# Projection of a three-layer block on one core: third bf16 parts shared by Pool and DVE, normalization applied by ACT

## The chip, the cores and the metric

One Trainium2 chip (trn2), one core. The metric is the device time of one execution of the whole program in microseconds; of several runs the median counts.

## The reference, cut to what matters

```python
# x: 4 x 1024 x 256, float32
x = x + 0.5 * ffn(layernorm(x))        # mixture of 16 experts, top 4
x = x + attn(layernorm(x))             # 16 heads of 16, causal
x = x + 0.5 * ffn(layernorm(x))

# layernorm(x) = (x - mean) / sqrt(var + 1e-5), over the last axis
# attn begins with
Q = (x @ WQ + bQ).reshape(b, s, h, dh).transpose(0, 2, 1, 3)
K = (x @ WK + bK).reshape(b, s, h, dh).transpose(0, 2, 1, 3)
V = (x @ WV + bV).reshape(b, s, h, dh).transpose(0, 2, 1, 3)
```

The change touches only the step that computes the layernorm in front of the attention and Q, K and V. It is called the projection here.

## The kernel before, in words

The program runs five blocks one after the other: constants, the first expert layer, the projection (`project`, L1076), the attention and the second expert layer. Between blocks all engines meet: the next one begins when every engine, and every DMA that the block waits for, is through. x stays in SBUF (`x_res`).

**The projection works on 8 chunks of 512 tokens** (chunk c, 0 to 7; 4 tiles of 128 tokens each). For a chunk:

- DVE takes mean and variance of the 4 tiles (`vector_stats`, L119 to L126). Pool takes the power -0.5 (`pool_root`, L135). DVE refines the root in four operations on 128x4 (`vector_rstd`, L140 to L143) and applies it: x minus mean times rstd, one operation of 128x256 for each tile (`vector_apply`, L150), into `xn`, of which there is one buffer.
- PE transposes the tiles (L160) into a ring of two PSUM banks, ACT copies them out (`scalar_copy`, L169) and makes the high half of the whole chunk (`scalar_hi`, L175), DVE makes the low half (`vector_lo`, L180).
- PE multiplies. Q and K come in four pieces of 128 features, i = 0 to 3, each in six matmuls of 512 columns into its own PSUM bank `qk_ps[i]`; V comes in 24 matmuls of 256 columns.
- Each piece of Q and K is cut in three bf16 parts, whose sum is the float32 value. In this text they are **cut(c,i)**: ACT adds the bias and writes the first part (L1160); **rest(c,i)**: DVE takes what is left over, in float32 (L1219); **second(c,i)**: ACT rounds that to the second part (L1152); **third(c,i)**: Pool subtracts the second part from the rest (L1192), both from SBUF.
- **store(c,i)**: SP sends the three parts of the piece (384 KB) to DRAM (L1130). SP does the stores strictly in the order i = 0, 1, 2, 3, each after its third(c,i). In chunks 2 to 5 four loads of 128 KB each stand between two stores of the chunk (`rows.load`, L1072): they fetch the rows for the attention on the first batch, whose tokens are in chunks 0 and 1. 16 stores and 48 loads fall into these four chunks.
- `cut` has one buffer for each i. So cut(c+1,i) on ACT waits until store(c,i) has landed (L1159, `stored[i]`), and rest(c+1,i) on DVE waits until third(c,i) is done.
- DVE adds the bias to V and writes it to `v_res` (`take_values`, L1224, twice for a chunk).

**The order of the work is written out by hand, and each engine keeps to its own.** In chunk c:

- ACT (`take`): cut(c,0), two copies, cut(c,1), two copies, hi, second(c,0), cut(c,2), second(c,1), cut(c,3), second(c,2), second(c,3). The copies and hi belong to chunk c+1.
- DVE (`chunk`): rest(c,0), statistics of c+2, rest(c,1), low half of c+1, rest(c,2), the four small operations and the four applications for c+2, rest(c,3), V twice.
- Pool: root for c+2, then third(c,0) to third(c,3).
- PE (`project_chunk`, `values`): piece 0, transposes of tiles 0 and 1 of c+1, piece 1, transposes of tiles 2 and 3, pieces 2 and 3, V.

The last two chunks have no statistics or applications to do. The block ends when the last store, store(7,3), has landed (L1142). The second expert layer and the first apply their layernorm on ACT already, with one activation for each tile (L523).

Of the kernel before, what the change touches and what calls it, by code (L numbers as in the profile page):

```python
# [28 lines left out]
P = 128  # L29
# [55 lines left out]
class Norm:  # L85
# [3 lines left out]
    def __init__(self, nc, ctx, name):  # L89
# [10 lines left out]
        self.root = sb("root", [P, CHUNK_TILES], F32)  # L100
        self.rstd = sb("rstd", [P, CHUNK_TILES], F32)
        self.fix = sb("fix", [P, CHUNK_TILES], F32)
        self.xn = sb("xn", [P, CHUNK_TILES, D], F32)
# [4 lines left out]
        self.veps_ready = sem("veps_ready")  # L108
        self.root_ready = sem("root_ready")
        self.xn_ready = sem("xn_ready")  # L110
        self.turned_ready = sem("turned_ready")
# [24 lines left out]

    def vector_rstd(self, dve, steps, k):

        dve.wait_ge(self.root_ready, k + 2)
        steps.then(dve.tensor_tensor(self.fix[:, :], self.root[:, :], self.root[:, :], ALU.mult))  # L140
        steps.then(dve.tensor_tensor(self.fix[:, :], self.fix[:, :], self.veps[:, :], ALU.mult))
        steps.then(dve.tensor_scalar(self.fix[:, :], self.fix[:, :], -0.5, 1.5, ALU.mult, ALU.add))
        steps.then(dve.tensor_tensor(self.rstd[:, :], self.root[:, :], self.fix[:, :], ALU.mult))  # L143

        dve.wait_ge(self.xt_ready, k * CHUNK_TILES + 2)

    def vector_apply(self, dve, x_res, c, tiles):

        for j in tiles:
            dve.tensor_scalar(self.xn[:, j, :].rearrange("p (a d) -> p a d", a=1),  # L150
                              x_res[:, bass.ds(c * CHUNK_TILES + j, 1), :],
                              self.mv[:, j, 0:1], self.rstd[:, j:j + 1],
                              ALU.subtract, ALU.mult).then_inc(self.xn_ready, 1)

# [921 lines left out]
def project(nc, norm, x_res, v_res, ident, weights, biases, parts, rows, done_with):  # L1076
# [3 lines left out]
    with ExitStack() as ctx:  # L1080
# [24 lines left out]
        second_ready = sem("second_ready")  # L1105
        third_ready = sem("third_ready")
        stored = [sem(f"stored{i}") for i in range(4)]
# [6 lines left out]
        def _(sp):  # L1114
# [9 lines left out]
            def store(c, load=None):  # L1124

                for i in range(4):
                    if load is not None and i:
                        rows.load(sp, 0, load, range(4 * i - 4, 4 * i))
                    sp.wait_ge(third_ready, c * 4 + i + 5)
                    sp.dma_start(parts[i // 2, :, (i % 2) * P:(i % 2 + 1) * P, bass.ds(c * CHUNK, CHUNK)]  # L1130
                                 .rearrange("r p t -> p r t"), cut[:, i, :, :]).then_inc(stored[i], 16)
# [14 lines left out]
        def _(act):  # L1146
# [6 lines left out]

            def take(c, par, more):

                for i in range(4):
# [10 lines left out]
                    if i:  # L1167
                        second(c, i - 1)
                second(c, 3)

            norm.scalar_start(act)
            for j in range(CHUNK_TILES):
                norm.scalar_copy(act, j, 0)
            norm.scalar_hi(act, 0, 0)
            for i in range(3):
                act.wait_ge(w_loaded[i], 16)
                act.activation(w_hi[:, i, :, :], w_stage[:, i, :, :], ACT.Copy).then_inc(w_hi_ready, 1)
            act.wait_ge(biases_loaded, 16 * bias_loads)
            with act.Fori(0, CHUNKS - 1) as c:
                take(c, (c + 1) % 2, True)  # L1180
            take(CHUNKS - 1, None, False)

        @block.gpsimd
        def _(pool):
            norm.pool_start(pool)
            norm.pool_root(pool, 0)
            norm.pool_root(pool, 1)
            pool.sem_inc(third_ready, 4)

            def third(c, i):  # L1190
                pool.wait_ge(second_ready, c * 4 + i + 1)
                pool.tensor_tensor(cut[:, i, 2, :], rest[:, i, :], cut[:, i, 1, :],  # L1192
                                   ALU.subtract).then_inc(third_ready, 1)

            with pool.Fori(0, CHUNKS - 2) as c:
                norm.pool_root(pool, c + 2)
                for i in range(4):
                    third(c, i)
            for c in (CHUNKS - 2, CHUNKS - 1):
                for i in range(4):  # L1200
                    third(c, i)

        @block.vector
        def _(dve):
# [6 lines left out]

            def apply(k):
                norm.vector_rstd(dve, steps, k)
                norm.vector_apply(dve, x_res, k, range(CHUNK_TILES))

            def rest_of(c, i):
                dve.wait_ge(first_ready, c * 4 + i + 1)
                dve.wait_ge(third_ready, c * 4 + i + 1)
                dve.scalar_tensor_tensor(rest[:, i, :], qk_ps[:, i, :], bias_cols[:, i // 2, i % 2:i % 2 + 1],  # L1219
                                         cut[:, i, 0, :], ALU.add, ALU.subtract).then_inc(rest_ready, 1)  # L1220

            def take_values(c, v):
# [4 lines left out]
                                  ALU.add).then_inc(v_free, 1)  # L1227

            dve.sem_inc(rest_ready, 4)
            stats(0)  # L1230
            apply(0)
            stats(1)
            norm.vector_lo(dve, 0, 0)
            for i in range(3):
                dve.wait_ge(w_hi_ready, i + 1)
                dve.tensor_tensor(w_lo[:, i, :, :], w_stage[:, i, :, :], w_hi[:, i, :, :].bitcast(F32),
                                  ALU.subtract).then_inc(w_lo_ready, 1)
            apply(1)
            per, at = steps.n // 2, steps.n

            def chunk(c, par, split, norms):
# [8 lines left out]
                if norms:  # L1250
                    apply(c + 2)
                rest_of(c, 3)
                take_values(c, 0)
                take_values(c, 1)

            with dve.Fori(0, CHUNKS - 2) as c:
# [688 lines left out]
```

## Time and profile before

| | us |
|---|---|
| median of 3 runs | 1577.11 (1573.95 to 1580.8) |
| the profiled execution, its own time | 1581.26 |
| its span, first to last instruction | 1579.5 |
| busy: PE | 1429.2 (90%) |
| busy: DVE | 1029.0 (65%) |
| busy: ACT | 775.6 (49%) |
| busy: POOL | 636.5 (40%) |

The profile is one execution. Times in its views are microseconds from the start of the span. The shares are means over all five blocks. The projection takes some 7% of the span, from 449 us, when its first instruction runs, to 565 us, when PE begins the attention.

### The profile page before, as it was taken

The numbers are of one execution on the slowest core, as the hardware profiler recorded it, in microseconds if no ns is written. First come the engines' busy times: TensorE is split into PE (matmuls) and PEld (weight loads), VectorE is DVE, ScalarE is ACT, GpSimd is POOL, SyncE is SP. The second block draws the span as 40 slices with busy tenths as digits, with TensorE's granted clock in tenths as the row PEclk, the third lists the DMA queues.
The fourth block names the chain that finished last, engine by engine and source line by source line (L and its number), as shares of the span: only waits on it lengthen the run. The fifth ranks groups of instructions, "written<-read, shape, count | busy, mean of one in ns | idle before, by whom it ended". The sixth has DMA issues, their size and how long they took to land. (4 is left out here: it accounts for less than half of the span.)

```text
span 1579.5 us, 32613 instructions
## 1 busy us (share of the span) xinstructions
PE 1429.2 (90%) x10020; PEld 978.9 (62%) x10020; DVE 1029.0 (65%) x2383; ACT 775.6 (49%) x1316; POOL 636.5 (40%) x676
## 2 busy tenths in 40 slices
PE   4899999999968879999999999999598999999997
PEld 3777888888846623443444344443276778888886
DVE  5675536365779678877788687784267564445557
ACT  4313565555125514665566466567362245655530
POOL 3371433766634460222222122222235406176764
PEclk9899999999979968999999999999879999999999
DMA  7741656887316910432224242200131227488873
GB/s 258 231 191 54 195 184 203 264 244 241 87 58 169 239 62 2 69 54 43 42 42 68 34 64 42 42 2 2 41 96 69 97 64 245 154 264 249 245 224 107
DMA packets 159219, 199.06 MB, mean 126 GB/s; under 512 B 18181, under 2 KB 132441, under 8 KB 159065
## 3 DMA queue, kind: packets, MB, share of 16 engines
q1 hardware_dynamic: 140632, 146.67, 34.9%
q0 software_dynamic: 18432, 50.36, 9.7%
q8 instruction: 95, 1.56, 0.5%
q14 instruction: 60, 0.48, 0.1%
HBM read 105.21 MB, written 91.49 MB: 125 GB/s over the span
## 5 line engine op out<-in xcount | busy, mean ns | idle before, releaser
L1576 ACT ACTIVATE attn_prob<-attn_b_ps 128x1024 f32<-128x1024 f32 (+3 forms) x352 | 304.1, 870 | 219.6 <-PE attn_b_ps L1744 217.7
L1622 DVE TENSOR_REDUCE attn_max_a<-attn_a_ps 128x1 f32<-128x512 f32 (+3 forms) x432 | 279.1, 669 | 72.5 <-PE attn_a_ps L1727 40.5
L475 POOL DMA_INDIRECT xs_dram<-ffn_xn,ffn_index x192 | 189.0, 984 | 229.1 <-DVE ffn_index L745 172.8
L1724 PE MATMUL attn_a_ps<-k_rows,q_rows 96*128 96x512 bf16 (+3 forms) x768 | 250.1, 348 | 21.2 <-DVEq L1614 7.5
L489 POOL DMA_INDIRECT ffn_gathered<-ys_dram,ffn_index x192 | 195.8, 1020 | 92.8 <-issue 56.0
L1520 POOL TENSOR_SCALAR_AFFINE_SELECT attn_prob<-attn_prob 128x512 f32<-128x512 f32 x128 | 81.3, 636 | 363.5 <-ACT attn_prob L1576 360.7
L789 DVE TENSOR_TENSOR ffn_xs_lo<-ffn_xt_ps,ffn_xs_hi 128x512 fp32r<-128x512 f32 x144 | 97.7, 679 | 160.1 <-ACT ffn_xs_hi L561 159.6
L1768 PE MATMUL attn_o_ps<-attn_prob,attn_v_now 128*17 128x256 f32 (+1 forms) x2560 | 187.8, 366 | 0.0
L1744 PE MATMUL attn_b_ps<-q_rows,k_rows 98*128 98x512 bf16 (+3 forms) x768 | 186.2, 330 | 0.3 <-ACT attn_prob L1576 0.3
L1724 PEld LDWEIGHTS attn_a_ps<-k_rows,q_rows 96*128 96x128 bf16 x768 | 75.0, 98 | 180.0 <-DVE attn_max_a L1622 103.2
L186 PE MATMUL ffn_gu_ps<-ffn_w_hi,ffn_xs_hi 128*128 x564 | 170.7, 303 | 2.1 <-DVE ffn_xs_lo L789 2.1
L188 PE MATMUL ffn_gu_ps<-ffn_w_lo,ffn_xs_hi 128*128 x564 | 158.4, 281 | 0.0
L187 PE MATMUL ffn_gu_ps<-ffn_w_hi,ffn_xs_lo 128*128 x564 | 158.1, 280 | 0.0
L991 PE MATMUL ffn_y_ps<-ffn_w_down,ffn_act_t 128*128 x564 | 155.6, 398 | 0.0
L592 ACT ACTIVATE ffn_silu<-ffn_xt_ps 128x512 f32<-128x512 f32 x64 | 38.4, 599 | 195.6 <-PE ffn_xt_ps L188 191.6
L1622 DVE TENSOR_REDUCE attn_max_b<-attn_a_ps 128x1 f32<-128x512 f32 (+3 forms) x176 | 111.4, 642 | 33.4 <-PE attn_a_ps L1727 30.7
L942 PE MATMUL ffn_y_ps<-ffn_w_down,ffn_act_f 128*128 128x256 f32 x512 | 125.0, 385 | 3.6 <-DVE x_res L818 3.6
L818 DVE SCALAR_TENSOR_TENSOR x_res<-ffn_y_ps,ffn_dense_score,x_res 128x256 f32<-128x256 f32 x256 | 111.1, 478 | 15.2 <-PE ffn_y_ps L942 9.8
L586 ACT ACTIVATE ffn_y<-ffn_y_ps 128x512 f32<-128x512 f32 x144 | 84.6, 589 | 70.9 <-PE ffn_y_ps L991 70.6
L942 PEld LDWEIGHTS ffn_y_ps<-ffn_w_down,ffn_act_f 128*128 128x128 f32 x512 | 97.0, 192 | 20.6 <-DVE x_res L818 3.6
L186 PEld LDWEIGHTS ffn_gu_ps<-ffn_w_hi,ffn_xs_hi 128*128 128x128 f32 x564 | 106.6, 189 | 2.9 <-issue 2.8
L808 DVE TENSOR_TENSOR ffn_act_f<-ffn_gu_ps,ffn_silu 128x512 f32<-128x512 f32 x64 | 44.2, 690 | 98.2 <-ACT ffn_silu L592 50.1
(196 smaller groups left out, 2691.7 us busy)
## 6 DMA issues: line engine op xcount, KB each, us to landing
ffn_xs<-xs_dram SPq DMA_DIRECT2D x138, 256.0 KB, 3.4
ys_dram<-ffn_y SPq DMA_DIRECT2D x138, 256.0 KB, 2.5
xs_dram<-ffn_y SPq DMA_DIRECT2D x16, 768.0 KB, 11.7
qk_parts<-proj_cut SPq DMA_DIRECT2D x32, 384.0 KB, 3.1
k_rows<-qk_parts SPq DMA_DIRECT2D x96, 128.0 KB, 4.5
q_rows<-qk_parts SPq DMA_DIRECT2D x96, 128.0 KB, 6.5
ffn_w_stage<-in_L_ffn_w_dram SPq DMA_DIRECT2D x64, 128.0 KB, 2.4
x_res<-in_L_attn_x_dram SPq DMA_DIRECT2D x4, 1024.0 KB, 8.3
```

Source lines behind the costliest of these rows:

```text
L186: pe.matmul(out, a_hi, b_hi, start=first, stop=False)
L187: pe.matmul(out, a_lo, b_hi, start=False, stop=False)
L188: return pe.matmul(out, a_hi, b_lo, start=False, stop=last)
L475: pool.indirect_dma_start(xs_dram[(b + 1) % 2], bass.IndirectOffsetOnAxis(index[:, b, i, k:k + 1], 0), xn[:, b % 2, i, :], None, bounds_ch ...
L489: pool.indirect_dma_start(gathered[:, t % G_RING, k, :], None, ys_dram[b], bass.IndirectOffsetOnAxis(index[:, b, i, k:k + 1], 0), bounds_c ...
L942: ins = pe.matmul(y_ps[:, j, i, :], act_f[:, k % 2, at:at + P], w_down[:, e, :], start=True, stop=True)
L991: ins = pe.matmul(y_ps[:, n % 2, j, :], act_t[:, n % 2, j * P:(j + 1) * P], w_down[:, bass.ds(of[j], 1), :].rearrange("p a d -> p (a d)"), ...
L1576: act.activation(prob[PROB[kt]][:, h:h + heads, prob_at(kt, kt * P):prob_at(kt, S)], b_ps[:, slot, :].rearrange("p (h t) -> p h t", h=head ...
L1622: dve.tensor_reduce(dst, a_ps[:, bank, 0:heads * keys].rearrange("p (h k) -> p h k", h=heads), AX.X, ALU.max).then_inc(a_free, 1)
L1724: ins = pe.matmul(a_ps[:, bank, i * keys:end], q_rows[q][0:SROWS, h0 + i, qt * P:(qt + 1) * P], k_rows[q][0:SROWS, h0 + i, first:first + k ...
L1744: ins = pe.matmul(b_ps[:, slot, at:at + end - begin], k_rows[q][0:depth, h, kt * P:(kt + 1) * P], q_rows[q][0:depth, h, begin:end], start= ...
L1768: ins = pe.matmul(o_ps[32 * h:32 * h + DH + 1, at:end], v_now[:, q, kt, h * (DH + 1):(h + 1) * (DH + 1)], prob[PROB[kt]][:, h, prob_at(kt, ...
```

## The change

Three things are changed, all in the projection.

1. The application of the layernorm moves from DVE to ACT: DVE also computes -mean times rstd (`nmr`, one more operation on 128x4) and signals `rstd_ready`; ACT computes x times rstd plus nmr for each of the four tiles. In chunk c ACT does this for chunk c+2 behind second(c,3), ahead of cut(c+1,0). For chunk 0 it stands ahead of the first copies, for chunk 1 ahead of cut(0,0).
2. third(c,1) and third(c,3) move from Pool to DVE. On DVE third(c,1) stands behind rest(c,3), third(c,3) behind both operations on V. Pool keeps third(c,0) and third(c,2).
3. `third_ready` becomes two semaphores, one for each engine, and SP and rest(c,i) wait on the one that belongs to i.

```diff
-    def vector_rstd(self, dve, steps, k):
+    def vector_rstd(self, dve, steps, k, taken):
 
         dve.wait_ge(self.root_ready, k + 2)
         steps.then(dve.tensor_tensor(self.fix[:, :], self.root[:, :], self.root[:, :], ALU.mult))
         steps.then(dve.tensor_tensor(self.fix[:, :], self.fix[:, :], self.veps[:, :], ALU.mult))
         steps.then(dve.tensor_scalar(self.fix[:, :], self.fix[:, :], -0.5, 1.5, ALU.mult, ALU.add))
+        if taken:
+            dve.wait_ge(self.xn_ready, k * CHUNK_TILES)
         steps.then(dve.tensor_tensor(self.rstd[:, :], self.root[:, :], self.fix[:, :], ALU.mult))
-
-        dve.wait_ge(self.xt_ready, k * CHUNK_TILES + 2)
-
-    def vector_apply(self, dve, x_res, c, tiles):
-
-        for j in tiles:
-            dve.tensor_scalar(self.xn[:, j, :].rearrange("p (a d) -> p a d", a=1),
-                              x_res[:, bass.ds(c * CHUNK_TILES + j, 1), :],
-                              self.mv[:, j, 0:1], self.rstd[:, j:j + 1],
-                              ALU.subtract, ALU.mult).then_inc(self.xn_ready, 1)
+        steps.then(dve.scalar_tensor_tensor(self.nmr[:, :], self.mv[:, :, 0], -1.0, self.rstd[:, :], ALU.mult, ALU.mult))
+        dve.sem_inc(self.rstd_ready, 1)
+
+    def scalar_apply(self, act, x_res, k, static):
+
+        act.wait_ge(self.rstd_ready, k + 1)
+        for j in range(CHUNK_TILES):
+            act.activation(self.xn[:, j, :].rearrange("p (a d) -> p a d", a=1),
+                           x_res[:, bass.ds(k * CHUNK_TILES + j, 1), :], ACT.Identity,
+                           bias=self.nmr[:, j:j + 1], scale=self.rstd[:, j:j + 1]).then_inc(self.xn_ready, 1)
...
-                    sp.wait_ge(third_ready, c * 4 + i + 5)
+                    sp.wait_ge(third_ready[i % 2], c * 2 + i // 2 + 3)
...
                 second(c, 3)
+                if norms:
+                    norm.scalar_apply(act, x_res, c + 2, False)
 
             norm.scalar_start(act)
+            norm.scalar_apply(act, x_res, 0, True)
             for j in range(CHUNK_TILES):
                 norm.scalar_copy(act, j, 0)
             norm.scalar_hi(act, 0, 0)
             for i in range(3):
                 act.wait_ge(w_loaded[i], 16)
                 act.activation(w_hi[:, i, :, :], w_stage[:, i, :, :], ACT.Copy).then_inc(w_hi_ready, 1)
+            norm.scalar_apply(act, x_res, 1, True)
             act.wait_ge(biases_loaded, 16 * bias_loads)
-            with act.Fori(0, CHUNKS - 1) as c:
-                take(c, (c + 1) % 2, True)
-            take(CHUNKS - 1, None, False)
+            with act.Fori(0, CHUNKS - 2) as c:
+                take(c, (c + 1) % 2, True, True)
+            take(CHUNKS - 2, (CHUNKS - 1) % 2, True, False)
+            take(CHUNKS - 1, None, False, False)
...
             def third(c, i):
                 pool.wait_ge(second_ready, c * 4 + i + 1)
                 pool.tensor_tensor(cut[:, i, 2, :], rest[:, i, :], cut[:, i, 1, :],
-                                   ALU.subtract).then_inc(third_ready, 1)
+                                   ALU.subtract).then_inc(third_ready[0], 1)
 
             with pool.Fori(0, CHUNKS - 2) as c:
                 norm.pool_root(pool, c + 2)
-                for i in range(4):
+                for i in (0, 2):
                     third(c, i)
...
-                dve.wait_ge(third_ready, c * 4 + i + 1)
+                dve.wait_ge(third_ready[i % 2], c * 2 + i // 2 + 1)
...
+            def third(c, i):
+                dve.wait_ge(second_ready, c * 4 + i + 1)
+                dve.tensor_tensor(cut[:, i, 2, :], rest[:, i, :], cut[:, i, 1, :],
+                                  ALU.subtract).then_inc(third_ready[1], 1)
...
                 rest_of(c, 2)
                 if norms:
-                    apply(c + 2)
+                    scales(c + 2)
                 rest_of(c, 3)
+                third(c, 1)
                 take_values(c, 0)
                 take_values(c, 1)
+                third(c, 3)
```

## Rows read from the trace of the kernel before

**Rows 1.** Busy time by stretch (us, busy and instructions by engine, clock, DMA share, GB/s)

```profile
481.00:494.00 13.00, 11.35 (x68) 9.29 (x67) 12.59 (x27) 8.22 (x16) 7.70 (x7) 1.00 0.35 121
534.00:548.00 14.00, 10.55 (x59) 8.37 (x59) 9.00 (x16) 7.32 (x14) 6.28 (x5) 1.00 1.02 233
```

**Rows 2.** Who waited for whom, 452 to 562 us

```profile
ACT proj_cut L1160 <- DMA qk_parts<-proj_cut: 21.5, 11, 2.9
```

**Rows 3.** DVE in order of time, chunks 0 to 3 (start, us, instruction)

```profile
464.37 0.75 DVE L1219 SCALAR_TENSOR_TENSOR proj_rest<-proj_qk_ps,proj_bias_cols,proj_cut 128x512 f32<-128x512 f32 x1 [0.72 <-ACT proj_cut L1160]
...
477.50 0.75 DVE L1219 SCALAR_TENSOR_TENSOR proj_rest<-proj_qk_ps,proj_bias_cols,proj_cut 128x512 f32<-128x512 f32 x1
...
489.05 0.75 DVE L1219 SCALAR_TENSOR_TENSOR proj_rest<-proj_qk_ps,proj_bias_cols,proj_cut 128x512 f32<-128x512 f32 x1
...
493.65 0.74 DVE L1219 SCALAR_TENSOR_TENSOR proj_rest<-proj_qk_ps,proj_bias_cols,proj_cut 128x512 f32<-128x512 f32 x1
494.31 0.48 DVE L140 TENSOR_TENSOR norm_fix<-norm_root 128x4 f32<-128x4 f32 x1
494.82 1.10 DVE L141 TENSOR_TENSOR norm_fix<-norm_fix,norm_veps 128x4 f32<-128x4 f32 x1
495.95 1.09 DVE L142 TENSOR_SCALAR norm_fix<-norm_fix 128x4 f32<-128x4 f32 x1
...
497.28 1.38 DVE L150 TENSOR_SCALAR norm_xn<-x_res,norm_mv,norm_rstd 128x256 f32 x4
498.58 0.75 DVE L1219 SCALAR_TENSOR_TENSOR proj_rest<-proj_qk_ps,proj_bias_cols,proj_cut 128x512 f32<-128x512 f32 x1
499.24 1.28 DVE L1224 TENSOR_TENSOR v_res<-proj_v_ps,proj_bias_v 128x512 f32 x2
500.60 0.75 DVE L1219 SCALAR_TENSOR_TENSOR proj_rest<-proj_qk_ps,proj_bias_cols,proj_cut 128x512 f32<-128x512 f32 x1
```

**Rows 4.** Issue and landing: store(3,0), then stores 1 to 3 of chunks 2 and 5

```profile
L1130 SPq DMA_DIRECT2D qk_parts<-proj_cut x1: 401/401/401, 508.9 to 508.9; - x1
DMA to landing us min/median/max: 3.1/3.1/3.1
...
L1130 SPq DMA_DIRECT2D qk_parts<-proj_cut x3: 427/427/427, 497.3 to 502.7; - x3
DMA to landing us min/median/max: 6.3/6.4/6.5
L1130 SPq DMA_DIRECT2D qk_parts<-proj_cut x3: 427/427/509, 538.3 to 543.6; - x3
DMA to landing us min/median/max: 5.4/6.7/7.7
```

**Rows 5.** All engines in order of time: Pool in chunk 2, the ends of chunks 3 and 6

```profile
492.91 4.11 POOL L1192 TENSOR_TENSOR proj_cut<-proj_rest,proj_cut 128x512 bf16<-128x512 f32 x3
...
510.45 2.33 DVE L150 TENSOR_SCALAR norm_xn<-x_res,norm_mv,norm_rstd 128x256 f32 x4
510.52 1.15 POOL L1192 TENSOR_TENSOR proj_cut<-proj_rest,proj_cut 128x512 bf16<-128x512 f32 x1 [0.52 <-ACT proj_cut L1152]
...
551.47 0.69 ACT L1160 ACTIVATE proj_cut<-proj_qk_ps,proj_bias_cols 128x512 bf16<-128x512 f32 x1 [2.59 <-DMA qk_parts<-proj_cut]
552.06 0.62 ACT L1152 ACTIVATE proj_cut<-proj_rest 128x512 bf16<-128x512 f32 x1
552.19 0.75 DVE L1219 SCALAR_TENSOR_TENSOR proj_rest<-proj_qk_ps,proj_bias_cols,proj_cut 128x512 f32<-128x512 f32 x1 [3.05 <-ACT proj_cut L1160]
...
552.75 2.31 POOL L1192 TENSOR_TENSOR proj_cut<-proj_rest,proj_cut 128x512 bf16<-128x512 f32 x2 [2.63 <-ACT proj_cut L1152]
```

**Rows 6.** Layernorm of the expert layer as ACT applies it, all 64 (ns minimum/median/maximum)

```profile
L523 ACT ACTIVATE ffn_xn<-x_res,ffn_nmr,ffn_rstd x64: 583/590/614, 16.1 to 1354.7; 128x256 f32<-128x256 f32 x64
```

**Rows 7.** The last six stores, and PE at the start of the attention

```profile
L1130 SPq DMA_DIRECT2D qk_parts<-proj_cut x6: 372/372/373, 554.1 to 561.6; - x6
DMA to landing us min/median/max: 2.6/2.6/2.7
565.09 1.01 PE L1724 MATMUL attn_a_ps<-k_rows,q_rows 96*128 96x512 bf16 x2 [7.54 <-DVEq L1614]
```

More of the change, by code:

```diff
@@ L101, in __init__ @@
         self.rstd = sb("rstd", [P, CHUNK_TILES], F32)
+        self.nmr = sb("nmr", [P, CHUNK_TILES], F32)
         self.fix = sb("fix", [P, CHUNK_TILES], F32)
@@ L109, in __init__ @@
         self.root_ready = sem("root_ready")
+        self.rstd_ready = sem("rstd_ready")
         self.xn_ready = sem("xn_ready")
@@ L1105, in project @@
         second_ready = sem("second_ready")
-        third_ready = sem("third_ready")
+        third_ready = [sem(f"third_ready{i}") for i in range(2)]
         stored = [sem(f"stored{i}") for i in range(4)]
@@ L1152, in second, with take @@
                 act.activation(cut[:, i, 1, :], rest[:, i, :], ACT.Copy).then_inc(second_ready, 1)
-            def take(c, par, more):
+            def take(c, par, more, norms):
                 for i in range(4):
@@ L1187, in _ @@
             norm.pool_root(pool, 1)
-            pool.sem_inc(third_ready, 4)
+            pool.sem_inc(third_ready[0], 2)
             def third(c, i):
@@ L1192, in third @@
                 pool.tensor_tensor(cut[:, i, 2, :], rest[:, i, :], cut[:, i, 1, :],
-                                   ALU.subtract).then_inc(third_ready, 1)
+                                   ALU.subtract).then_inc(third_ready[0], 1)
             with pool.Fori(0, CHUNKS - 2) as c:
                 norm.pool_root(pool, c + 2)
-                for i in range(4):
+                for i in (0, 2):
                     third(c, i)
             for c in (CHUNKS - 2, CHUNKS - 1):
-                for i in range(4):
+                for i in (0, 2):
                     third(c, i)
@@ L1210, in stats, with scales @@
                 norm.vector_stats(dve, steps, x_res, k, range(CHUNK_TILES))
-            def apply(k):
-                norm.vector_rstd(dve, steps, k)
-                norm.vector_apply(dve, x_res, k, range(CHUNK_TILES))
+            def scales(k, taken=True):
+                norm.vector_rstd(dve, steps, k, taken)
             def rest_of(c, i):
                 dve.wait_ge(first_ready, c * 4 + i + 1)
-                dve.wait_ge(third_ready, c * 4 + i + 1)
+                dve.wait_ge(third_ready[i % 2], c * 2 + i // 2 + 1)
                 dve.scalar_tensor_tensor(rest[:, i, :], qk_ps[:, i, :], bias_cols[:, i // 2, i % 2:i % 2 + 1],
@@ L1227, in take_values @@
                                   ALU.add).then_inc(v_free, 1)
+            def third(c, i):
+                dve.wait_ge(second_ready, c * 4 + i + 1)
+                dve.tensor_tensor(cut[:, i, 2, :], rest[:, i, :], cut[:, i, 1, :],
+                                  ALU.subtract).then_inc(third_ready[1], 1)
+            dve.sem_inc(third_ready[1], 2)
             dve.sem_inc(rest_ready, 4)
             stats(0)
-            apply(0)
+            scales(0, False)
             stats(1)
@@ L1237, in _ @@
                                   ALU.subtract).then_inc(w_lo_ready, 1)
-            apply(1)
+            scales(1)
             per, at = steps.n // 2, steps.n
```

## The prediction

> **What bounds the kernel now.** Only the projection changes, so I read that stretch alone. First the busy times by stretch: in 481 to 494 us DVE is busy 12.59 of 13 us and the DMA engines 0.35; in 534 to 548 us DVE is down to 9.00 of 14 and the DMA share is 1.02 [rows 1]. The stage has two regimes. Then the waits: ACT stands 21.5 us, in 11 pieces, in front of cut(c,i) until a store has landed [rows 2]. That is the second regime.
>
> **First regime, chunks 0 to 2: DVE.** rest(1,0), rest(2,0) and rest(3,0) start at 477.50, 489.05 and 500.60: a chunk takes 11.55 us, and DVE's rows stand without a gap [rows 3]. In this chain the four operations on 128x4 take from 494.31 to 497.28, 2.97 us, where an unhindered one has 0.16 to 0.2. Two of them show 1.09 and 1.10, the time of one Pool operation: at that moment Pool runs three thirds in a row, 4.11 us [rows 5]. So about 2.2 us of each chunk is DVE blocked by Pool.
>
> **Second regime, chunks 3 to 6: the stores.** In chunks 2 to 5 SP puts four loads between two stores. Store(c,0) lands 3.1 us after its issue, stores 1 to 3 after 5.4 to 7.7 us [rows 4]. Issues of store(2,1) and store(5,1) are at 497.3 and 538.3, three chunks apart: 13.67 us a chunk. Today's loop runs from store(c,1) landing over cut(c+1,1), copies, hi, second and third(c+1,0) on Pool, store(c+1,0) and four loads to store(c+1,1). Store(c,3), which lands last, is not in it: DVE waited 3.05 us for cut(6,3), which came at 551.47 when store(5,3) had landed [rows 5], but third(6,1) had long been done by Pool.
>
> **The change, part by part.**
>
> *Application to ACT.* One ACT operation of this form has 583 to 614 ns [rows 6] (DVE: 1.38 us for four, rows 3). On ACT the next operation begins 0.59 us after one of 0.69 [rows 5], so with the same overlap four cost 4 x 0.5 = 2.0 us. DVE loses 1.30 us a chunk (497.28 to 498.58) and gets one small operation, 0.2.
>
> *Two thirds to DVE.* Nearest row: V on DVE, two in 1.28 us, next rest 1.36 after the first start [rows 3], so 0.65 each, 1.3 for two. Pool sheds two of about 1.15.
>
> *First regime, new period.* rest(c,0) to rest(c,2) stays 4.60 (489.05 to 493.65). Then rest 0.66; the small operations are blocked until third(c,0) ends, 0.6; then again by third(c,2), which starts 1.45 behind rest(c,2) (rest 0.72, second 0.62, release 0.1) and takes 1.15; two operations follow: rest(c,3) comes 3.05 behind rest(c,2), where it was 4.93 (493.65 to 498.58). From there ACT is the longer way: 0.72 to second(c,3), 0.54 for it, 2.0 for the applications, 0.72 for cut(c+1,0) up to rest(c+1,0). Sum 4.60 + 3.05 + 0.72 + 0.54 + 2.0 + 0.72 = 11.63. DVE's own thirds and V (2.65) lie beside it. **The gain of the shorter DVE chain is spent by ACT: no change, 11.55 against 11.63.** If neither block happened it would be 9.9 to 10.5; I take 11.6, since Pool's operation falls inside the four small ones by 0.6 us.
>
> *Start.* The first transpose waits for ACT instead of DVE (nmr and signal 0.25, longer operation 0.2), and the four applications stand ahead of the copies: hi of chunk 0 comes 0.65 later. The applications for chunk 1 stand ahead of cut(0,0): another 0.85. rest(0,0) moves from 464.37 to 465.87. Chunk 0 took 13.13 (464.37 to 477.50); it has room of its own, so with the shorter small operations I work it out at 12.3. rest(1,0) is then +0.7, rest(2,0) +0.8: 489.85.
>
> *third(c,1) behind rest(c,3).* This is what matters. store(c,1) now waits for rest(c,3). In chunk 2: 489.85 + 4.60 + 3.05 + 0.66 + 0.65 + 0.15 for the release = 498.95, against 497.3: **+1.6**. From chunk 3 on, rest(c,3) needs cut(c,3), and that needs store(c-1,3), the last to land. A new loop arises: store(c-1,1) issued; store(c-1,3) issued 5.4 later (497.3 to 502.7, SP's loads between); landing 6.4 later [rows 4]; so 11.8, and I take 12.0 (in chunk 5 it was 5.3 + 7.7 = 13.0, with a queue that had not drained; now more time lies ahead of store(c,1)). Then cut(c,3) to rest(c,3) 0.72 and rest 0.66, as at 551.47, 552.19 [rows 5]; third 0.65; releases 0.23. That is 2.3 from landing to store(c,1). But second(c,2) starts 0.59 behind cut(c,3) (552.06), Pool's third(c,2) 1.28 behind it (552.75), and DVE's third(c,1) would start 1.38 behind it: Pool comes first by 0.1, and DVE is blocked until 2.43. So 3.3. Period 12.0 + 3.3 = 15.3 against 13.67; three periods (to store(5,1)): 3 x 1.6 = **+4.8**.
>
> Here row and rule can be weighed. At 510.45 DVE starts a row of applications and Pool a third at 510.52; yet DVE's four take 2.33 us instead of 1.38 [rows 5]: Pool won although DVE's record begins 0.07 earlier. The Trainium skill (SBUF — State Buffer, "Who interferes with whom") says that a DVE operation with two SBUF inputs contends with a GpSimd operation that reads SBUF, and that the one issued first holds the ports for its whole instruction. By that rule alone an order turned round by 0.1 us would give 2.3 instead of 3.3; by the row a small lead of DVE doesn't help it, so I keep 3.3.
>
> *Leaving the second regime.* store(5,3) lands 12.0 behind store(5,1), not 13.0: **-1.1** with the rounding. cut(6,3) thus moves from 551.47 to about 556.8, +5.3.
>
> *The tail.* Before, from cut(6,3) to the landing of store(7,3): 551.47 to 564.3 (561.6 + 2.7, rows 7), 12.8. New, counted from cut(6,3): third(6,1) blocked until 2.43, done 3.1, store(6,1) issued 3.2, landed 5.85; V to 4.45, third(6,3) to 5.1, store 5.2, landed 7.85; cut(7,1) 5.95; rest(7,0) 5.1; second(7,0) 6.5, cut(7,2) 7.05; cut(7,3) 8.2, rest(7,3) 8.9; second(7,2) 8.8; Pool third(7,2) 9.45 to 10.6; DVE third(7,1) to 11.25, V to 12.6, third(7,3) to 13.25; store 13.35, landed 16.05. **+3.2**: thirds that Pool did beside DVE now stand in DVE's row, and cut(7,1), cut(7,3) wait for stores that left late. PE had idled 7.54 us before the attention [rows 7] and starts later by the same amount; nothing behind absorbs it, since the blocks meet.
>
> **Sum:** +1.6 + 4.8 - 1.1 + 3.2 = **+8.5 us**. The profiled execution, 1581.26, would become 1589.8; the median 1577.11 becomes 1585.6. It lies 4 us below that execution, and I set the forecast against it. About 0.5%, 7.9 us, is what a measurement of this kernel tells from no change; the forecast is just above that.
>
> **Rivals.**
>
> *A. The DMA queue sets the pace* (0.15). Its share is 1.02 [rows 1]. If landings follow the queued work and not the issue, a later store(c,1) costs nothing: period stays 13.67, so L = 13.67 - 3.3 = 10.3. Sum 1.6 + 0 - 2.7 + 3.2 = +2.1, 1579. Against: in chunk 2 all three stores took 6.3 to 6.5 at SP's own spacing [rows 4], no queue growing.
>
> *B. The queue drains, faster* (0.12). With more time between groups stores 1 to 3 land in 3.1 us like store(c,0). Then L = 5.4 + 3.1 = 8.5, and the first regime's 11.6 holds throughout: 1.6 - 3 x 2.04 - 4.5 + 3.2 = -5.8, 1571; with unblocked small operations in chunks 0 to 2 another -3.3, 1568. It decides as soon as L is under about 8.4. Against: four loads go out directly ahead of each of these stores in any case.
>
> *C. Pool doesn't block DVE's thirds* (0.13). One us less in three periods, twice in the tail: +3.5, 1580.6.
>
> *D. The queue stays as slow as in chunk 5* (0.08). L = 13.0: 16.3 a chunk, +12.5, 1589.6.
>
> **Numbers.** The forecast's case has 0.52, spread about 2 us: 0.3 above the bound of 7.9, 0.22 within. Slower by over 0.5%: 0.3 + 0.08 = 0.38, and 0.02 from C's spread, 0.40. Within: 0.22 + A 0.15 + C 0.11 + 0.04 of B = 0.52. Faster: the rest of B, 0.08. The case's own range is 1582 to 1590; the range over the cases, 1574 to 1591, leaves out most of B and the top of D.
>
> **What would show it.** Right: waits of POOL or DVE thirds between landing and store(c,1); stores (c,1) some 15 us apart; third(c,1) on DVE at about 1.8 us where it is blocked; rest(1,0) to rest(2,0) still 11.6; ACT's application at 0.58; the last store's landing 8 us later. Wrong: store(c,1) still 13.7 apart (A), landings near 3 us (B), thirds on DVE of 0.7 right behind rest(c,3) (C), or a period of chunks 1 and 2 near 10.

## The result, and the profile after

| | before | after |
|---|---|---|
| median of 7 runs each, us | 1575.48 (1572.37 to 1580.8) | 1583.83 (1582.94 to 1587.16) |
| ratio, 95% interval | | 1.006 (1.0042 to 1.0079) |
| the profiled execution, its own time | 1581.26 | 1583.83 |
| its span | 1579.5 | 1582.0 |
| projection, first instruction on DVE to PE's start of the attention | 449.75 to 565.09: 115.34 | 449.75 to 574.35: 124.60 |

The kernel became slower by 8.35 us where 8.5 was forecast. The two profiled executions are only 2.6 us apart, though the projection is 9.26 us longer in the one of after. The rest of the program differs by the other 6.7 us, and nothing was changed there: one execution of this program varies by several us outside the projection. So from here on a kernel is judged by the ratio of its time to that of the kernel before, over several executions, and its profile by the **stage length** of the last row.

Busy time in the page of after (engine, us, share of the span, instructions):

```profile
PE 1430.7 (90%) x10020; PEld 982.7 (62%) x10020; DVE 1027.6 (65%) x2375; ACT 790.9 (50%) x1348; POOL 617.8 (39%) x660
```

ACT has 15 us more, POOL 19 us less, DVE hardly anything less. What DVE gave away it got back in thirds.

DVE in order of time in after, chunks 1 and 2:

```profile
479.15 0.75 DVE L1227 SCALAR_TENSOR_TENSOR proj_rest<-proj_qk_ps,proj_bias_cols,proj_cut 128x512 f32<-128x512 f32 x1 [0.95 <-ACT proj_cut L1164]
...
483.75 0.74 DVE L1227 SCALAR_TENSOR_TENSOR proj_rest<-proj_qk_ps,proj_bias_cols,proj_cut 128x512 f32<-128x512 f32 x1
484.41 0.47 DVE L142 TENSOR_TENSOR norm_fix<-norm_root 128x4 f32<-128x4 f32 x1
484.91 0.16 DVE L143 TENSOR_TENSOR norm_fix<-norm_fix,norm_veps 128x4 f32<-128x4 f32 x1
...
485.31 1.11 DVE L147 TENSOR_TENSOR norm_rstd<-norm_root,norm_fix 128x4 f32<-128x4 f32 x1
486.46 0.16 DVE L148 SCALAR_TENSOR_TENSOR norm_nmr<-norm_mv,norm_rstd 128x4 f32<-128x4 f32 x1
486.92 0.75 DVE L1227 SCALAR_TENSOR_TENSOR proj_rest<-proj_qk_ps,proj_bias_cols,proj_cut 128x512 f32<-128x512 f32 x1 [0.30 <-DVE norm_nmr L148]
487.58 0.68 DVE L1239 TENSOR_TENSOR proj_cut<-proj_rest,proj_cut 128x512 bf16<-128x512 f32 x1
...
491.01 0.75 DVE L1227 SCALAR_TENSOR_TENSOR proj_rest<-proj_qk_ps,proj_bias_cols,proj_cut 128x512 f32<-128x512 f32 x1 [0.95 <-ACT proj_cut L1164]
```

Set beside [rows 3]: DVE now has gaps (0.95 us, for ACT's cut) where it had none; rest(c,3) follows rest(c,2) by 3.17 us instead of 4.93; one small operation is blocked for a Pool operation (1.11) instead of two. And the chunk still takes 11.86 us (479.15 to 491.01).

Stores 1 to 3 of chunks 2 and 5 in after (issue, then issue to landing), beside [rows 4]:

```profile
L1134 SPq DMA_DIRECT2D qk_parts<-proj_cut x3: 408/427/435, 500.2 to 505.4; - x3
DMA to landing us min/median/max: 5.7/6.0/6.6
...
L1134 SPq DMA_DIRECT2D qk_parts<-proj_cut x3: 401/427/431, 544.8 to 550.5; - x3
DMA to landing us min/median/max: 3.4/6.8/7.3
```

Issues of store(2,1) and store(5,1) are now 44.7 us apart instead of 40.9 (41.0 from the rounded rows 4). How one of these periods closes, all engines in order of time around the end of chunk 3:

```profile
512.18 0.69 ACT L1164 ACTIVATE proj_cut<-proj_qk_ps,proj_bias_cols 128x512 bf16<-128x512 f32 x1 [2.12 <-PE proj_qk_ps L192]
...
512.90 0.75 DVE L1227 SCALAR_TENSOR_TENSOR proj_rest<-proj_qk_ps,proj_bias_cols,proj_cut 128x512 f32<-128x512 f32 x1 [1.21 <-ACT proj_cut L1164]
513.46 1.15 POOL L1201 TENSOR_TENSOR proj_cut<-proj_rest,proj_cut 128x512 bf16<-128x512 f32 x1 [2.59 <-ACT proj_cut L1156]
513.56 1.59 DVE L1239 TENSOR_TENSOR proj_cut<-proj_rest,proj_cut 128x512 bf16<-128x512 f32 x1
...
515.18 0.40 SPq L1134 DMA_DIRECT2D qk_parts<-proj_cut  x1
```

Store(2,3) was issued at 505.4 and landed 6.6 us later, at 512.09. The profile puts ACT's wait for cut(3,3) down to PE, whose last matmul has a modelled end at 512.18. The landing explains the start: cut(3,3) begins 0.08 us behind it, and so do cut(4,3), cut(5,3) and cut(6,3) in this kernel, and the same four in the kernel before. From there: cut(3,3) 512.18, rest(3,3) 512.90, and then third(3,1), which needed neither of the two. It starts 0.10 behind Pool's third(3,2) and takes 1.59 us instead of 0.68. Only then does store(3,1) leave. That is the loop of the prediction, with the block in it.

Three waits out of the view of 452 to 570 us in after (us in total, times, longest), then one of 452 to 562 us in the kernel before:

```profile
DVE proj_rest L1227 <- ACT proj_cut L1164: 21.9, 15, 3.7
ACT proj_cut L1164 <- DMA qk_parts<-proj_cut: 19.4, 8, 3.7
ACT proj_cut L1164 <- PE proj_qk_ps L192: 6.8, 4, 2.2
```

```profile
DVE proj_rest L1219 <- ACT proj_cut L1160: 13.8, 12, 3.0
```

ACT's wait for the stores has 19.4 us for 21.5 [rows 2]. Three of the four waits put to PE (5.6 us) also ended 0.08 us behind a landing; with them it is 25.0. DVE's wait for ACT's cuts rises from 13.8 to 21.9. Neither sum is the 9.3 us of the stage: a wait costs only what is queued behind it.

The tail in after, ACT, DVE and PE:

```profile
557.37 0.69 ACT L1164 ACTIVATE proj_cut<-proj_qk_ps,proj_bias_cols 128x512 bf16<-128x512 f32 x1 [1.34 <-DMA qk_parts<-proj_cut]
558.75 1.61 DVE L1239 TENSOR_TENSOR proj_cut<-proj_rest,proj_cut 128x512 bf16<-128x512 f32 x1
563.33 0.69 ACT L1164 ACTIVATE proj_cut<-proj_qk_ps,proj_bias_cols 128x512 bf16<-128x512 f32 x1 [3.25 <-DMA qk_parts<-proj_cut]
566.91 1.59 DVE L1239 TENSOR_TENSOR proj_cut<-proj_rest,proj_cut 128x512 bf16<-128x512 f32 x1
569.62 0.67 DVE L1239 TENSOR_TENSOR proj_cut<-proj_rest,proj_cut 128x512 bf16<-128x512 f32 x1
574.35 1.01 PE L1740 MATMUL attn_a_ps<-k_rows,q_rows 96*128 96x512 bf16 x2 [10.13 <-DVEq L1630]
```

From cut(6,3) to the landing of the last store (issued at 570.5, landed 3.1 later) it is 16.2 us, before 12.8. PE's idle time ahead of the attention grows from 7.54 [rows 7] to 10.13.

### The profile page after: what moved, and what is told of

The parts are those of the page before. It is cut to its first block and busy times, and to the rows that moved or that the text cites. A ratio compares the mean times of both kernels' runs of the same rounds, so it can differ in the third digit from the quotient of the medians.

```text
span 1582.0 us, 32621 instructions
## 1 busy us (share of the span) xinstructions
PE 1430.7 (90%) x10020; PEld 982.7 (62%) x10020; DVE 1027.6 (65%) x2375; ACT 790.9 (50%) x1348; POOL 617.8 (39%) x660
```

## The experiments

All kernels were timed in 5 rounds against the kernel before on the same chip (e1 to e8 on one chip, e9 to e11 on another). The ratio is the estimate over these rounds with its 95% interval; the plain quotient of the medians differs from it by up to 0.0012. "Stage" is the stage length of the one profiled execution, to be set against 115.34 (before) and 124.60 (after). How much the stage varies from execution to execution was not measured. Its difference from before and that of the medians disagree by up to 3 us (e10), so a difference of 1 or 2 us between two stages is only a hint unless its steps show where it arises.

The theory: (i) the cost is third(c,1) standing behind rest(c,3) on DVE, in the loop and in the tail; (ii) Pool's third(c,2) lengthens it by blocking; (iii) the application on ACT gains nothing in the first regime and costs some at the start. The first rival: the application on ACT is what costs. The second: the loads between the stores, not the thirds, set the pace.

### One part at a time

**e1_apply_only**, the change with all thirds on Pool again (first the loop of Pool, then DVE's chunk):

```diff
-                for i in (0, 2):
+                for i in range(4):
                     third(c, i)
...
                 rest_of(c, 3)
-                third(c, 1)
                 take_values(c, 0)
                 take_values(c, 1)
-                third(c, 3)
```

> The layernorm is applied by ACT as in the change, but Pool makes all four third parts again. Theory (the cost is the order of the stores, third(c,1) behind rest(c,3)): store(c,1) leaves early again, so the loop of chunks 3 to 6 is back at 13.7 us and the tail from cut(6,3) to the last landing at 12.8. What stays is the start (+2.0, as rest(0,0) moved in the changed kernel from 464.37 to 466.35) and a longer chunk in the first regime, as Pool's three thirds in a row block the small operations again: 12.3 instead of 11.55 for two chunks. Together +3 to +4 us over before. Rival (ACT's 2.0 us for the four applications, in the chain of each chunk, are the cost): chunks 3 to 6 stay near 15 us, +8 us or more.

**e2_thirds_only**, the kernel before with the thirds shared as in the change; the application stays on DVE (DVE's chunk; Pool's loop runs over 0 and 2):

```diff
                 rest_of(c, 3)
+                third(c, 1)
                 take_values(c, 0)
                 take_values(c, 1)
+                third(c, 3)
```

> Third parts 1 and 3 go to DVE as in the change, DVE also keeps the applications. Theory: store(c,1) still waits for rest(c,3) and so for the landing of store(c-1,3); from store(2,1) to the last landing the changed kernel needed 6.4 us more than before, and this one needs the same; store(2,1) itself is 2 us late, as rest(2,3) still stands behind statistics and applications. +7 to +9 us over before; blocked third(c,1) of 1.6 us on DVE, periods of 14.2 to 15.5 us. Rival (ACT is the cost): at most +2 us.

| | ratio to before | stage | stores (c,1) issued at |
|---|---|---|---|
| e1_apply_only | 1.0022 (1.0006 to 1.0037) | 118.70 | 499.5, 513.6, 527.2, 540.3 |
| e2_thirds_only | 1.0058 (1.0036 to 1.008) | 124.73 | 495.6, 511.0, 526.6, 542.1 |

The thirds alone reproduce the whole loss: ratio 1.0058 beside the change's 1.006, stage +9.4 beside +9.26, and a period of 15.5 us. Without them the period is 13.6, as before, and the application alone costs 3.4 us. The parts are not additive. Counted from the start of the stage, store(2,1) leaves 1.7 us later than before in e2, 3.5 later in e1 and 2.8 later in the change; the three periods to store(5,1) are 5.6 us longer in e2, but only 3.7 in the change, where two of the three closing stores landed sooner. In chunks 1 and 2 neither part is any good by itself: they take 12.8 and 13.4 us in e1 (12.3 was expected), 12.0 and 11.9 in e2, where each had 11.55. The thirds of e2 on DVE, all 16 (ns minimum, median, maximum):

```profile
L1231 DVE TENSOR_TENSOR proj_cut<-proj_rest,proj_cut x16: 674/680/1601, 471.0 to 566.3; 128x512 bf16<-128x512 f32 x16
```

### The place of third(c,1), and Pool's block

**e3_early_third**, the change with third(c,1) ahead of rest(c,3):

```diff
-                rest_of(c, 3)
                 third(c, 1)
+                rest_of(c, 3)
```

> The changed kernel with one line moved: on DVE third(c,1) stands ahead of rest(c,3). Theory: store(c,1) no longer waits for the landing of store(c-1,3), the loop is back at 13.7 us, third(c,1) is not blocked (0.68), tail 12.9. Only the start remains: +2 us over before (1 to 4). Rival (the wider split itself, DVE's load or ACT's applications): stays at +6 to +8.

Measured 1.002 (1.0004 to 1.0035), stage 121.17. By time that is +3 us (1 to 5.5), within the expected 1 to 4; in the profile only 3.4 us of the change's 9.3 come back, and the stage is 5.8 over before. The two parts that the theory speaks of behaved: the tail from cut(6,3) is 12.7 us again (before 12.8), and stores (c,1) are 14.0 apart (500.0 to 542.0 in three periods). What is left lies in the first regime: store(2,1) leaves 4.2 us later than before, later than in the change. DVE in e3, chunk 1:

```profile
486.48 0.69 DVE L1239 TENSOR_TENSOR proj_cut<-proj_rest,proj_cut 128x512 bf16<-128x512 f32 x1
487.09 0.75 DVE L1227 SCALAR_TENSOR_TENSOR proj_rest<-proj_qk_ps,proj_bias_cols,proj_cut 128x512 f32<-128x512 f32 x1
...
491.18 0.75 DVE L1227 SCALAR_TENSOR_TENSOR proj_rest<-proj_qk_ps,proj_bias_cols,proj_cut 128x512 f32<-128x512 f32 x1 [1.55 <-ACT proj_cut L1164]
```

From rest(c,2) to rest(c,3) it is now 3.63 us instead of 3.17 (483.46 to 487.09), and behind rest(c,3) stand second(c,3), four applications and cut(c+1,0) on ACT: DVE now waits 1.55 us for that cut, and chunk 2 takes 12.78 us (491.18 to 503.96) instead of 11.87, chunk 1 even 13.17. Half of the 0.9 us of chunk 2 is that 0.46; the other half lies ahead of rest(c,2), where DVE waits for hi, and was not followed further (the granted clock of 481 to 494 us is 0.87 here and 1.00 in the change; e5 has 0.87 there too and chunks of 11.87). So either place of third(c,1) costs: behind rest(c,3) the store, ahead of it ACT.

**e6_three_on_dve** takes Pool away from beside it: Pool keeps third(c,0) only, DVE has 1, 2 and 3 (Pool's loop, then DVE's chunk).

```diff
-                for i in (0, 2):
+                for i in (0,):
...
                 rest_of(c, 3)
                 third(c, 1)
+                third(c, 2)
```

> The changed kernel with third(c,2) on DVE too, behind third(c,1); Pool makes third(c,0) only. DVE gets one operation more (0.6 us a chunk), but no Pool operation runs beside third(c,1). Theory (DVE's third(c,1) loses 0.9 to 1.0 us to Pool's third(c,2) on the shared access to SBUF): third(c,1) is 0.68 instead of 1.59, store(c,1) leaves 0.9 earlier behind its landing, and the small operations lose their second block too: 2 to 4 us faster than the changed kernel, +4 to +6 over before. Rival (the record of 1.59 is something else, for example the mixed types of the operation): third(c,1) keeps 1.6, and the kernel is slower than the changed one by 0.6 us a chunk, +12.

The first answer is e6's thirds on DVE, the second those of after:

```profile
L1239 DVE TENSOR_TENSOR proj_cut<-proj_rest,proj_cut x24: 679/682/687, 474.3 to 563.0; 128x512 bf16<-128x512 f32 x24
```

```profile
L1239 DVE TENSOR_TENSOR proj_cut<-proj_rest,proj_cut x16: 674/680/1609, 475.7 to 569.6; 128x512 bf16<-128x512 f32 x16
```

With no Pool third beside them, none of 24 is longer than 0.69 us, though third(c,1) still starts right behind rest(c,3). In after five have 1.59 to 1.61, each with a third on Pool that began 0.10 earlier. So the block is shown, and the rival (mixed types) is out: the types are the same in the 24. That is the exclusive lock which the Trainium skill describes (SBUF — State Buffer, "Who interferes with whom"), and the runs agree. Measured 1.0017 (1.0 to 1.0034), stage 117.05: with **more** work on DVE 7.5 us of the 9.3 are back in the profile, where 2 to 4 were expected (by time +2.7 us over before, 0 to 5.4, where +4 to +6 were). 3.6 of the 7.5 come ahead of store(2,1): in the first regime L147 is no longer blocked either (it takes 0.16), and a chunk takes 10.95 us. The three periods give 1.1, the way to cut(6,3) 1.1, and the tail 1.7, with Pool's share gone from the chain.

**e5_pool_first_two** shares two and two, but by the order in which they are ready: Pool 0 and 1, DVE 2 and 3.

```diff
-                for i in (0, 2):
+                for i in (0, 1):
...
                 rest_of(c, 3)
-                third(c, 1)
+                third(c, 2)
```

> The changed kernel with the split turned: Pool makes third parts 0 and 1, DVE 2 and 3. As many operations on each engine as in the change. Theory: store(c,1) depends on Pool alone again and does not wait for rest(c,3), while Pool is idle when DVE makes third(c,2), so nothing is blocked there. What stays is the start (+2.0) and about +0.5 of the first regime; the loop of chunks 3 to 6 at 13.7 to 14, the tail from cut(6,3) some 1 us over before, as V stands between the last two thirds. +3 to +4.5 us over before. Rival (what costs is DVE's longer row and ACT's longer row, whatever part goes where): +7 to +9 like the change.

Measured 1.0033 (1.0015 to 1.005), stage 117.43, stores (c,1) 13.7 apart (493.8 to 535.0), as before the change. The number of thirds on DVE is the same as in the change; only which ones differs, and in the profile 7.2 of the 9.3 us are gone. Its time puts less of it back: 1.0033 against 1.006, and the two intervals still touch (up to 1.005, from 1.0042). That the order costs is shown by the steps of the profiles (period 13.7 for 14.9, tail 13.3 for 16.2) more clearly than by the times.

### The loads between the stores

**e4_loads_last**, the kernel before with the chunk's 12 loads behind its four stores instead of between them:

```diff
                 for i in range(4):
-                    if load is not None and i:
-                        rows.load(sp, 0, load, range(4 * i - 4, 4 * i))
                     sp.wait_ge(third_ready, c * 4 + i + 5)
...
+                if load is not None:
+                    rows.load(sp, 0, load, range(12))
```

> The kernel before, with SP issuing the four stores of a chunk one after the other and the twelve loads behind them, instead of four loads between two stores. Theory (what costs in chunks 3 to 6 is that a store stands behind loads in SP and in the queues, 5.4 to 7.7 us to its landing): stores 1 to 3 land within 3 to 4 us, cut(c+1,i) waits for none, and these chunks fall towards DVE's 11.55 us; but the DMA engines were busy 0.88 to 1.02, so not under about 12.5: -3 to -6 us against before. Rival (the DMA engines are full, any order gives the same): within 1 us of before, periods 13.7.

Measured 1.0025 (1.0009 to 1.0042), stage 117.76: the theory missed, a gain was expected and it got slower. The three periods are 1.4 us shorter in all, but the way to cut(6,3) is 2.9 longer and the tail 2.7. Stores of chunks 2 and 3 in e4:

```profile
L1128 SPq DMA_DIRECT2D qk_parts<-proj_cut x4: 372/372/373, 496.2 to 502.6; - x4
DMA to landing us min/median/max: 2.7/2.8/4.0
...
L1128 SPq DMA_DIRECT2D qk_parts<-proj_cut x4: 372/457/576, 508.8 to 514.1; - x4
DMA to landing us min/median/max: 7.4/8.7/10.0
```

The stores of chunk 2, with no loads ahead of them, land in 2.7 to 4.0 us; those of chunk 3 follow 12 loads and take 7.4 to 10.0, and cut(4,0) waits 4.10 us. Those of chunk 4 follow 12 loads too, but the first of them leaves 9.5 us behind store(3,3), where store(3,0) left 6.3 behind store(2,3); they land in 3.3 to 4.9. Chunk 5, 6.3 behind again, has 8.2 to 10.4. The queue was not emptied, only filled at one place.

**e7_spread_loads**, the kernel before with two or three loads behind each store, some of them as late as chunk 6:

```diff
+                    for _ in range(counts[i] if counts else 0):
+                        q, g = loads.pop(0)
+                        rows.load(sp, 0, q, (g,))
...
             for c in range(first, first + QUADS):
-                store(c, c - first)
+                store(c, (3, 2, 2, 3))
+            store(first + QUADS, (2, 2, 2, 2))
```

> The kernel before, with the 48 loads of the first batch spread over five chunks instead of four (2 or 3 behind each store of chunks 2 to 5, 2 behind each of chunk 6) instead of four between two stores. Theory (a store behind four loads lands late, and that sets the period): issue spacing of the stores 1.5 to 2.0 instead of 2.7 us, landings of stores 1 to 3 at 4.5 to 6 us, periods 12 to 13 in chunks 3 to 6, chunk 7 about 1 us longer: -2 to -5 us against before. Rival (the DMA engines are full in these chunks): the same bytes in more time help by less than 2 us, landings stay over 6.

Measured 0.9988 (0.9972 to 1.0005), stage 111.32. Eight stores of chunks 3 and 4 in e7:

```profile
L1130 SPq DMA_DIRECT2D qk_parts<-proj_cut x8: 400/414/602, 506.6 to 528.7; - x8
DMA to landing us min/median/max: 3.0/4.9/5.4
```

The same eight of the kernel before have a median of 6.2. Stores (c,1) are 12.2 apart (494.2 to 530.8 in three periods) where they were 13.6, and the stage is 4.0 us shorter; by time the interval still includes no change. The tail from cut(6,3) took 17.9 us instead of 12.8, where 1 us more was expected. In e4 and e7 the time of landing follows what is queued ahead of the store, and the loop follows the landing. The changed kernel itself was not run with its loads spread.

### Versions built from the parts

**e8_rebuilt**: the split of e5; the application of chunks 0 and 1 back on DVE; the others on ACT ahead of second(c,3), so that they don't wait for rest(c,3).

```diff
-                second(c, 3)
                 if norms:
                     norm.scalar_apply(act, x_res, c + 2, False)
+                second(c, 3)
```

> Both ideas of the change kept and the costs found so far avoided: DVE applies the layernorm for chunks 0 and 1, ACT for the others but ahead of second(c,3) instead of behind it; Pool makes third parts 0 and 1, DVE 2 and 3. Theory: start as before (0), chunks 0 to 2 at 10.6 to 11.2 us instead of 11.55, loop of the stores 13.7 as before, tail +1: between -2 and +1 against before. Rival (ACT's applications cost wherever they stand): +2 or more.

Measured 0.9994 (0.9976 to 1.0012), stage 114.24, first-regime period 10.97. The start is 0.4 us over before instead of 2.0, a chunk takes 0.9 less than in e5, and with both repairs the change is back at zero. The next two add e7's loads to it, spread as in e7 (**e9_rebuilt_spread**), and two behind each store of chunks 2 to 7 (**e11_rebuilt_spread6**):

```diff
-            for c in range(first, first + QUADS):
-                store(c, (3, 2, 2, 3))
-            store(first + QUADS, (2, 2, 2, 2))
-            store(CHUNKS - 1)
+            for c in range(first, CHUNKS):
+                store(c, (2, 2, 2, 2))
```

> e8 and e7 together: the rebuilt split, and the loads spread over five chunks. Theory (two regimes, each with its own limit): e8 took 1.1 us from the stage, nearly all in chunks 0 to 2, e7 4.0 us in chunks 3 to 6; both regimes are shortened, -4 to -7 us against before. In the chunks that the stores hold no longer DVE's shorter row shows now as well. Rival (one limit only, DVE or the stores): no better than e7, -3.

> As e9, with the loads spread over all six chunks 2 to 7, two behind each store, in chunk 7 too. Theory: landings of stores 1 to 3 at 4 to 5 us in chunks 2 to 6, another 1 us off, but in chunk 7 the last stores stand behind loads and the block's end waits for store(7,3): +1.5 to +2. Together within 1.5 us of e9. Rival (the DMA engines' total is the limit): the same as e9 or slower by the 2 us of the tail.

**e10_three_spread** is e9 with Pool at third(c,0) alone and DVE at 1, 2, 3, as in e6:

> As e9, but Pool makes third part 0 alone and DVE 1, 2 and 3. e6 had periods of 10.95 us in the first regime with this split. Theory: where the stores no longer hold the chunk, store(c,1) behind rest(c,3) costs little; but it is still the only place where this kernel could lose against e9. Within 2 us of e9, on the slow side: -2 to -6 against before. Rival (Pool's share is what slows DVE): 2 us faster than e9.

The last four columns are steps of the stage against before, in us: up to store(2,1); the three periods to store(5,1); from there to cut(6,3); the tail to the last landing. PE begins the attention 0.8 us behind that landing in every run, so the steps add up to the stage.

| | ratio to before | stage | start | periods | to cut(6,3) | tail |
|---|---|---|---|---|---|---|
| e7_spread_loads | 0.9988 (0.9972 to 1.0005) | 111.32 | -1.4 | -4.4 | -3.4 | +5.1 |
| e9_rebuilt_spread | 0.9978 (0.9961 to 0.9994) | 110.38 | -2.0 | -3.9 | -3.1 | +4.1 |
| e10_three_spread | 0.9964 (0.9946 to 0.9981) | 110.92 | -2.0 | -4.6 | -2.9 | +5.1 |
| e11_rebuilt_spread6 | 0.9969 (0.9953 to 0.9986) | 110.74 | -2.2 | -7.6 | -3.7 | +8.8 |

All three beat both kernels, by 0.2 to 0.4% of the kernel before; they are not told apart from one another. In e10 a chunk of the first regime takes 10.53 us (487.24 to 497.77). Of the 4.4 to 5.0 us of their stages, e7 has 4.0 with the loads alone, so the rest of the rebuilding is worth 1 or less there, which the times do not separate. In e11 the stores hold no chunk any more: stores (c,1) of chunks 2 to 4 are 10.94 us apart, the period of the first regime. Its tail is 8.8 us over before, 4.7 over e9's, where 1.5 to 2 were expected, so the gain moved to the end of the block. A version with the short period and the short tail was not run.

## Why the prediction was right

The forecast was 1585.6, or +8.5; measured 1583.83, or +8.35. By its own steps, each moment against that of before:

| step | forecast | measured in the trace |
|---|---|---|
| store(2,1) issued | +1.6 | 500.17 for 497.34: +2.82 |
| three periods to store(5,1) | +4.8 | 44.67 for 40.93: +3.74 |
| from there to cut(6,3) | -1.1 | 12.53 for 13.20: -0.67 |
| tail to the last landing | +3.2 | 16.18 for 12.81: +3.37 |
| sum | +8.5 | +9.26 |

- **The mechanism** is shown: e2 has the whole loss without the application; e5, with the same number of thirds on DVE in another order, has most of it back in the profile. In e2 the steps are +1.7, +5.6, -1.2 and +3.4 (cut(6,3) at 554.1, last landing at 570.3).
- **That the sum came so near is in part luck.** The start was 1.2 us short and the periods 1.1 too long, and the two cancel. The interval of the ratio, 1.0042 to 1.0079, is +6.6 to +12.4 us.
- **Start, the largest term mis-sized.** "rest(0,0) moves from 464.37 to 465.87" was 466.35; "chunk 0 ... I work it out at 12.3" took 12.80; "11.63" a chunk was 11.87. The application itself has 2.07 for four, as taken. Of the 1.2 us, 0.5 arise ahead of rest(0,0), 0.5 in chunk 0 and 0.2 in chunk 1. From rest(2,0) to store(2,1) it is 9.16 for the 9.10 of the forecast. Which step ahead of rest(0,0) was short was not tried by itself.
- **First regime, no gain**, held for the two parts together (11.87 for 11.55), and the gain is spent in the chain over rest(c,3) and ACT's applications: in e8, with the applications ahead of second(c,3), a chunk has 10.97 us, and in e6, with ACT's order as in the change but one block by Pool fewer ahead of rest(c,3), 10.95. The forecast did not ask what each part would do alone (12.8 to 13.4 and 11.9 to 12.0).
- **The period, 15.3 forecast, 14.9 measured** (15.0, 14.2, 15.5). From landing to store(c,1) took 3.1 instead of 3.3 (0.10 behind Pool, 1.59 instead of 1.8). L was taken as 12.0 and was 11.9, 11.1, 12.4: the stores landed a little earlier in the middle chunk. This was the weakest number of the sum, the bounds were 8.5 and 13.0, and e4 and e7 show why: it is no constant but follows from what SP queued ahead.
- **Rule or row:** the order was not turned round, Pool was first by 0.10 as worked out, and 1.59 against 0.68 decides for the block. Whether a lead of DVE would have helped depends on its size. The kernel before has both cases, an application beside a third on Pool (the first line is the first of the four that [rows 5] show as one row of 2.33):

```profile
510.45 1.36 DVE L150 TENSOR_SCALAR norm_xn<-x_res,norm_mv,norm_rstd 128x256 f32 x1
...
525.05 0.41 DVE L150 TENSOR_SCALAR norm_xn<-x_res,norm_mv,norm_rstd 128x256 f32 x1
525.18 1.30 POOL L1192 TENSOR_TENSOR proj_cut<-proj_rest,proj_cut 128x512 bf16<-128x512 f32 x1 [1.56 <-ACT proj_cut L1152]
```

With its record 0.06 us ahead of Pool's DVE took 1.36 instead of 0.40, so it lost; 0.13 ahead it kept its 0.41, and Pool took 1.30 instead of 1.15. These are two rows and no experiment, and of applications, which read one large tensor where third(c,1) reads two. So the forecast's "a small lead of DVE doesn't help it" holds for the row it was read from and not for a lead twice as long.
- **The rivals.** A (period stays 13.67) falls with 14.9. B (landings near 3 us) came true for store 1 alone, 3.4 us in chunk 5; store 3, which closes the loop, took 5.8 to 6.9. C (no block) falls with 1.59. D (L of 13) falls with 11.1 to 12.4. e7 shows that B's side was real: with fewer loads ahead of a store, landings come down to 4.9 (median) and the period to 12.2. The change did nothing of that kind.
- The measured +8.35 is about 1 us under the stage's +9.26, within what executions differ by outside the projection. The median of before went from 1577.11 to 1575.48 with four more runs, so the forecast was nearer in its difference than in its time.

## What to carry to other kernels

When work is shared between two engines, look at what stands ahead of each piece on its new engine, not at the busy sums: here a piece that was ready early was put behind one that waits for the last transfer, and eight us were lost while both engines had room. Share by the order in which pieces become ready, the earliest to the engine that is free. Before such a loop is tuned, see what is queued ahead of the transfer that closes it; spreading small loads over a longer stretch took 4.0 us off the stage here, the best sharing of arithmetic alone (e8) 1.1, both by one profile each, and neither alone is told from no change by time. Count the tail too, where the loads that were moved stand ahead of the last stores.

## What the runs showed of the hardware that was not expected

**The matrix clock fell in the projection.** Busy time by stretch in after (busy and instructions by engine, clock, DMA share, GB/s), then one stretch of the kernel before:

```profile
481.00:494.00 13.00, 11.14 (x63) 8.84 (x62) 11.24 (x30) 9.84 (x19) 4.11 (x4) 1.00 0.35 121
494.00:507.00 13.00, 11.28 (x57) 9.25 (x56) 10.48 (x24) 7.37 (x16) 4.92 (x4) 0.87 0.73 156
508.00:522.00 14.00, 11.27 (x58) 9.20 (x57) 10.36 (x23) 8.96 (x18) 4.04 (x3) 0.88 0.94 216
537.00:552.00 15.00, 10.79 (x48) 8.69 (x48) 8.33 (x15) 8.93 (x17) 3.11 (x3) 0.77 0.87 203
```

```profile
508.00:522.00 14.00, 10.64 (x58) 8.44 (x59) 11.62 (x25) 7.00 (x14) 6.69 (x6) 1.00 0.89 216
```

PE in after around the end of chunk 3:

```profile
511.55 0.39 PE L191 MATMUL proj_qk_ps<-norm_xt_hi,proj_w_lo 128*128 128x512 f32 x1
511.78 0.40 PE L192 MATMUL proj_qk_ps<-norm_xt_lo,proj_w_hi 128*128 128x512 f32 x1
514.86 0.97 PE L164 MATMUL norm_turned<-ident,norm_xn 128*128 128x128 f32 x4 [2.68 <-ACT norm_xn L155]
516.51 0.63 PE L192 MATMUL proj_qk_ps<-norm_xt_lo,proj_w_hi 128*128 128x512 f32 x1
516.94 0.63 PE L190 MATMUL proj_qk_ps<-norm_xt_hi,proj_w_hi 128*128 128x512 f32 x1
```

The transposes of the next chunk now wait for ACT's application, which stands last in ACT's order. PE idles 2.68 us, and afterwards the matmuls follow each other at 0.43 us instead of 0.23: the lower of the two levels, 1.2 instead of 2.4 GHz. The granted clock of the stretch is 0.88 where it was 1.00. e1 shows the same (0.87 to 0.89) with a period of 13.6, and e5 has 0.76 from 508 to 522 us with 13.7, so the fall alone does not lengthen the loop; what it cost in the first chunks was not measured by itself. Moving the application is not the only way to it: in e2, with the application on DVE, PE idles 2.08 us for ACT's copies at 511 us, and the stretches from 508 and from 537 us have 0.88 and 0.89. In e7, e8 and e10 the four stretches have 0.98 to 1.00.

**A DVE operation on four columns costs as much as Pool's on 512 while Pool is reading.** L147 (128x4) takes 1.11 us beside a Pool third that began 0.08 earlier, and 0.16 without it (e6): it waits for the rest of Pool's operation, 1.17 us in all, and not in proportion to its own size. It goes the other way too: third(c,0), which begins 0.37 us behind DVE's low half (1.22 us) in chunks 1 to 5 of after, takes 1.86 to 1.89 us on Pool instead of 1.15.

**Landing times vary almost fourfold within one kernel.** In e4 a store of 384 KB took 2.7 us with nothing ahead of it and up to 10.4 behind 12 loads.
